# Two-layer early fusion on eight cores: expert gates multiplied behind the second layer, and the tokenizer's projections for attention issued together

**Profiler page.** How to read it: one execution, slowest core, us unless ns; L and a number is a source line. 1 busy time by engine, 2 the same in 40 slices (tenths; PEclk the granted TensorE clock), 3 DMA queues, 4 the chain that set the end, 5 groups by cost and what they waited for, 6 DMA issues and landing times. The chain is left out here.

```text
span 470.8 us, 8207 instructions; the slowest of 8 cores (465.3 to 470.8 us)
## 1 busy us (share of the span) xinstructions
PE 376.4 (80%) x2958; PEld 198.9 (42%) x2958; DVE 326.3 (69%) x652; ACT 260.5 (55%) x688; POOL 131.5 (28%) x97
## 2 busy tenths in 40 slices
PE   2597996915999988998899979982687677799995
PEld 1222222202656666575666657661423322333331
DVE  2548966725788979888998889979613834764552
ACT  2252215404789968996989868860254332254541
POOL 1392632501320045631369012725101101100000
PEclk9888578855799989999999989997599976979998
DMA  8963001990169004930189000000000004406200
GB/s 213 370 228 127 3 1 51 152 100 1 50 120 130 7 15 94 158 41 2 52 143 112 1 1 2 2 1 1 0 0 1 1 1 108 162 0 217 70 2 17
DMA packets 25260, 32.47 MB, mean 69 GB/s; under 512 B 3556, under 2 KB 22020, under 8 KB 24708
## 3 DMA queue, kind: packets, MB, share of 16 engines
q1 hardware_dynamic: 25220, 31.94, 32.1%
HBM read 26.77 MB, written 5.16 MB: 68 GB/s over the span
## 5 line engine op out<-in xcount | busy, mean ns | idle before, releaser
L1016 ACT ACTIVATE a_e<-a_s,a_nmx 128x384 f32<-128x384 f32 x192 | 111.4, 595 | 15.5 <-DVE a_nmx L1098 15.2
L1098 DVE TENSOR_REDUCE a_nmx<-a_s 128x2 f32<-128x768 f32 x96 | 91.2, 951 | 10.6 <-PE a_s L886 10.1
L896 PE MATMUL a_t<-w,a_e 128*128 128x128 f32 x576 | 87.0, 284 | 8.6 <-DVE a_dt L1126 7.0
L896 PEld LDWEIGHTS a_t<-w,a_e 128*128 128x128 f32 x576 | 68.8, 145 | 29.3 <-DVE a_dt L1126 11.4
L1126 DVE COPY a_dt<-a_t 128x384 f32<-128x384 f32 x96 | 51.8, 540 | 0.4 <-PE a_t L896 0.3
L1024 ACT COPY a_dt<-a_t 128x384 f32<-128x384 f32 x96 | 47.6, 496 | 7.0 <-PE a_t L896 6.8
L1797 DVE TENSOR_TENSOR k_gw<-k_gl,k_wb 128x768 f32<-128x768 f32 x32 | 30.2, 957 | 25.8 <-ACT k_gl L1743 22.5
L1743 ACT ACTIVATE k_gl<-k_l 128x768 f32<-128x768 f32 x36 | 28.9, 812 | 31.0 <-PE k_l L1654 30.9
L1016 ACT ACTIVATION_READ_ACCUMULATOR a_e<-a_s,a_nmx 128x1 f32 x192 | 41.6, 217 | 0.0
L886 PE MATMUL a_s<-n_ke,n_qe 96*128 96x384 bf16 x96 | 25.7, 353 | 16.8 <-SPq L810 11.8
L1654 PE MATMUL k_l<-k_hTr,w 64*128 64x384 f32 x144 | 35.2, 576 | 0.0
(11 more groups left out here) (352 smaller groups left out, 634.5 us busy)
## 6 DMA issues: line engine op xcount, KB each, us to landing
k_wb<-k_gates SPq DMA_DIRECT2D x16, 384.0 KB, 7.7
n_scratch<-n_parts SPq DMA_DIRECT2D x16, 288.0 KB, 2.9
w<-pack_dram SPq DMA_DIRECT2D x1, 3446.0 KB, 29.2
n_qe<-n_scratch SPq DMA_DIRECT2D x12, 192.0 KB, 7.2
n_ke<-n_scratch SPq DMA_DIRECT2D x12, 192.0 KB, 8.9
a_qe<-n_scratch SPq DMA_DIRECT2D x12, 192.0 KB, 7.2
a_ke<-n_scratch SPq DMA_DIRECT2D x12, 192.0 KB, 8.6
x_r<-x_dram SPq DMA_DIRECT2D x4, 512.0 KB, 9.6
```

The costliest lines, as they stand in the source:

```text
L896: mm = pe.transpose(t_ps[m][:, 128 * j:128 * j + 128], E[u % 3][:, m, 128 * j:128 * j + 128], W("ident"))
L1016: a = act.activation(E[u % 3][:, m, :], s_ps[u % 2][:, m, 0:L], ACT.Exp, bias=nmx[:, u % 4, m:m + 1], accum_out=Z[k][:, u, m:m + 1])
L1098: v.tensor_reduce(nmx[:, u % 4, :], s_ps[u % 2][:, :, 0:L], AX_X, ALU.max, negate=True).then_inc(s["mx"], 1)
```

**Timings so far.**

| what | before |
|---|---|
| median time of the slowest core | 473.42 us (lowest 473.13) |
| the profiled execution | 472.66 us, span 470.8 us on its slowest core |
| spans of the 8 cores | 465.3 to 470.8 us |
| TensorE, VectorE, ScalarE, GpSimd busy | 80%, 69%, 55%, 28% of the span |
| granted TensorE clock, mean of a core | 0.876 to 0.894 of full speed |
| multiplications by the gate on VectorE | 32 of 128x768, 957 ns each |
| Gelu on ScalarE | 36 of 128x768, 812 ns each |
| matmuls of first and second expert layer | 144 and 128 (and 16 of the shared one), 64x384 and 128x384 moving |
| packets of DMA under 2 KB | 22,020 of 25,260 |

**Reference program.**

```python
h = _L0_tok_ref(x, ...)                        # 256 tokens of 64 channels an image
h = jnp.concatenate([h, txt], axis=1)          # + 128 text tokens
h = h + _L0_attn_ref(_layernorm(h), ...)       # q, k: 16 half-heads of 16 channels
h = h + _L0_ffn_ref(_layernorm(h), ...)        # 4 experts, 2 chosen
h = h + _L1_attn_ref(_layernorm(h), ...)
h = h + _L1_ffn_ref(_layernorm(h), ...)

def _L1_ffn_ref(x, Wr, W1s, b1s, W2s, b2s, W1p, b1p, W2p, b2p):
    shared = gelu(x @ W1s + b1s) @ W2s + b2s
    rw = jax.nn.softmax(x @ Wr, axis=-1)
    topw, topi = jax.lax.top_k(rw, K)
    topw = topw / jnp.sum(topw, axis=-1, keepdims=True)
    mask = jnp.sum(jax.nn.one_hot(topi, E, dtype=topw.dtype) * topw[..., None], axis=-2)
    h = gelu(jnp.einsum('bsd,edf->bsef', x, W1p) + b1p)
    priv = jnp.einsum('bsef,efd->bsed', h, W2p) + b2p
    routed = jnp.einsum('bsed,bse->bsd', priv, mask)
    return shared + routed
```

**Modification.** Three things are changed.

- **Front of attention.** The columns of the q and k weights are permuted, so that a partition of the projected tile is (channel, half-head) instead of (half-head, channel). The scratch is laid out to match, and a load reads and writes for each partition two runs of 8 half-heads x 384 tokens of bf16 (6,144 bytes) where it had 16 runs of 768 bytes. Stores keep their runs of 768 bytes. This holds for all four images.
- **Tokenizer.** The front's eight steps get banks of their own and are issued together ahead of the last pair's value projections; the first two key projections are issued ahead of the queries.
- **Token stage.** The second layer takes the Gelu's output directly. Each expert's two halves go into one of three PSUM banks, VectorE multiplies the bank by the gate (128x384) and adds the product to a sum in SBUF (128x384). The expert biases go in with the last transposition, which becomes a matmul with the identity. y runs two units behind x instead of four, there are two PSUM slots of first-layer output instead of three, the ranking of the gates is split from the rest of the routing, and the list of steps is reordered. The gates are copied with four DMA issues a pair instead of eight, into a buffer for each pair.

```diff
-    front["scratch"] = nc.dram_tensor("n_scratch", (3, 2, 16, 16, L), BF16, kind="Internal").ap()
+    front["scratch"] = nc.dram_tensor("n_scratch", (3, 2, 2, 128, L), BF16, kind="Internal").ap()
...
-        sp.dma_start(scratch[:, t // 2, 8 * (t % 2):8 * (t % 2) + 8].rearrange("q m d n -> (m d) q n"), parts[:, t]).then_inc(in_dram[t // 2], 16)
+        sp.dma_start(scratch[:, t // 2, t % 2].rearrange("q p n -> p q n"), parts[:, t]).then_inc(in_dram[t // 2], 16)
...
         for g in groups:
             part = (Q_PARTS, K_PARTS)[side][g]
-            sp.dma_start((qe, ke)[side][16 * g:16 * g + 16, :, :], scratch[part, side].rearrange("m d n -> d m n")).then_inc(done, 16)
+            sp.dma_start((qe, ke)[side][16 * g:16 * g + 16, :, :].rearrange("d (c m) n -> d c (m n)", c=2),
+                         scratch[part, side].rearrange("c (d m) n -> d c (m n)", m=8)).then_inc(done, 16)
...
-        front_ps = [(ahead_ps, stats_ps)[j % 2] for j in range(len(FRONT))]
+        front_ps = [ahead_ps, stats_ps, misc, bps[0], bps[1], kv_ps[0], kv_ps[1], ahead_ps]
+        rest = [front["rest"][0], front["rest"][1], tb[0][0], tb[0][1]]
...
-                        if c >= 2:
-                            pe.wait_ge(s["e_rest"], c - 1)
...
                     if name == "vg":
-                        pe.wait_ge(s["e_rest"], min(c + 3, 4))
-                        wait_for(pe, s["e_val"], c - 1)
                         mm = pe.matmul(bank[:, :], hT[:, 128 * c:128 * c + 128], W("avg"), start=True, stop=True)
                     mm.then_inc(s["e_ps"], 1)
...
+                def keys(n, pair):
+                    if pair == 0:
+                        wait_for(pe, s["vs"], CH * n)
+                    if pair == 1:
+                        wait_for(pe, s["b_used"], CH * n)
+                    if pair >= 2:
+                        pe.wait_ge(s["tb"], HALF * n + pair - 1)
+                    project(wk, n, pair, (kv_ps, bps)[pair % 2]).then_inc(s["k_ps"], 1)
...
+                        if pair < HALF and (n > 0 or pair > 1):
+                            keys(n, pair)
                         if pair > 0:
                             pe.wait_ge(s["tb"], HALF * n + pair)
...
+                            if last:
+                                for j in range(len(FRONT)):
+                                    attention_front(j)
+                                pe.wait_ge(s["e_val"], 2)
                         else:
                             pe.wait_ge(s["vs"], CH * n + 2 * pair)
...
                             if last:
-                                for j in range(5):
-                                    attention_front(j)
+                                pe.wait_ge(s["e_rest"], 4)
                             else:
                                 patches(n + 1)
...
                 stats(0)
                 patches(0)
                 stats_back(0)
+                keys(0, 0)
+                keys(0, 1)
                 queries(0)
                 scores(0)
                 stats(1)
...
                 attention_front(1)
+                attention_front(2)
                 exponentials(1)
-                attention_front(2)
                 attention_mid(0)
                 attention_front(3)
+                attention_front(4)
                 attention_mid(1)
+                attention_front(5)
+                attention_front(6)
+                attention_mid(2)
                 values(1, 0)
-                attention_front(4)
-                attention_mid(2)
                 attention_mid(3)
+                attention_front(7)
                 for pair in range(1, HALF):
-                    attention_front(4 + pair)
                     values(1, pair)
...
                         attention_rest(1)
+                        attention_rest(2)
                     v.wait_ge(s["p1"], n + 1)
                     v.tensor_tensor(p2[:, :], p1[:, :], rp[:, :], ALU.mult).then_inc(s["p2"], 1)
                     if last:
-                        attention_rest(2)
                         attention_rest(3)
...
+NE, LAG = E1 + 1, 2
 EXPERT = (E1, *range(E1))
 UNITS = 2 * NE
-FIRST_LAYER, WEIGHTED, SECOND_LAYER = ([f"{step}{j}" for j in range(UNITS)] for step in "xmy")
+FIRST_LAYER, SECOND_LAYER = ([f"{step}{j}" for j in range(UNITS)] for step in "xy")
...
-    f_l10:1 g_ln:0 f_l11:1 g_hn:0 g_norm:0 f_l12:1 g_gate:0 r0_top:1 f_l20:1 g_out:0 r1_ln:0 f_l21:1 f_l22:1 r0_wt:1 f_pick:1 r1_hn:0
-    r1_norm:0 f_l3:1 r1_logits:0 r1_top:0 x0:0 x1:0 x2:0 r1_wt:0 f_out:1 g_ln:1 y0:0 x3:0 y1:0 g_hn:1 g_norm:1 m2:0 m3:0 g_gate:1 x4:0 m4:0 y2:0
+    f_l10:0 f_l11:0 r0_wt:0 r0_ln:1 f_l12:0 f_l20:0 f_l21:0 f_l22:0 r0_hn:1 r0_norm:1 f_pick:0 r0_logits:1 f_l3:0 f_out:0
+    f_l10:1 g_ln:0 r0_rank:1 f_l11:1 g_hn:0 g_norm:0 f_l12:1 r0_top:1 g_gate:0 f_l20:1 g_out:0 r1_ln:0 f_l21:1 f_l22:1 r0_wt:1 f_pick:1
+    r1_hn:0 r1_norm:0 r1_logits:0 f_l3:1 r1_rank:0 r1_top:0 x0:0 x1:0 r1_wt:0 f_out:1 g_ln:1
 """
-BESIDE = {5: "g_out:1 r1_ln:1", 8: "r1_hn:1 r1_norm:1", 9: "r1_logits:1 r1_top:1", 12: "r1_wt:1", UNITS + 6: "x_out:0"}
+BESIDE = {4: "g_hn:1 g_norm:1", 5: "g_gate:1", 6: "g_out:1 r1_ln:1", 9: "r1_hn:1 r1_norm:1", 10: "r1_logits:1 r1_rank:1 r1_top:1", 14: "r1_wt:1",
+          UNITS + 4: "x_out:0"}
...
 def token_order():
     order = CHAINS.split()
     tiles = [(j, p) for p in range(PAIRS) for j in range(UNITS)]
-    done = set(order)
-    for t in range(5, len(tiles) + LAG):
+    sums = {}
+    for p in range(PAIRS):
+        for i in range(NE):
+            late = 7 + i if p == 0 and 0 < i < 4 else 0
+            sums.setdefault(max(UNITS * p + 2 * i + 1 + LAG, late), []).append("m%d:%d" % (i, p))
+    for t in range(2, len(tiles) + LAG):
         if t < len(tiles):
             order.append("x%d:%d" % tiles[t])
-            if tiles[t][0] > 1:
-                order.append("m%d:%d" % tiles[t])
-        if t - LAG >= 0 and "y%d:%d" % tiles[t - LAG] not in done:
-            order.append("y%d:%d" % tiles[t - LAG])
-        order += BESIDE.get(t, "").split()
+        order.append("y%d:%d" % tiles[t - LAG])
+        order += sums.get(t, []) + BESIDE.get(t, "").split()
     order.append("x_out:%d" % (PAIRS - 1))
     return [(step, int(n)) for step, n in (x.split(":") for x in order)]
...
-        ftotal, xtotal = sb("ftotal", [128, L]), sb("xtotal", [128, L])
+        ftotal, xtotal = sb("ftotal", [128, L]), sb("xtotal", [128, PAIRS, L])
+        term = [sb(f"term{k}", [128, L]) for k in range(2)]
...
         gl = [sb(f"gl{k}", [128, PER, L]) for k in range(GL)]
-        gw = [sb(f"gw{k}", [128, PER, L]) for k in range(GW)]
-        wb = sb("wb", [128, E1, PER, L])
-        gates = nc.dram_tensor("k_gates", (PAIRS, E1, PER, L), F32, kind="Internal").ap()
...
+                        sp.dma_start(gates[p, i], wTf["r1"][32 * i:32 * i + E1, p, :]).then_inc(s["w_dram"], 16)
                     sp.wait_ge(s["w_dram"], 32 * p + 32)
-                    for e in range(E1):
-                        wait_for(sp, s["gw"], 2 * E1 * (p - 1) + 2 * e + 2 if p else 0)
-                        sp.dma_start(wb[:, e], gates[p:p + 1, e].broadcast_to([128, PER, L])).then_inc(s[f"wb{e}"], 16)
+                    for g in range(2):
+                        for i, rows in enumerate(HALVES):
+                            sp.dma_start(wb[rows, p, 4 * g:4 * g + 4], gates[p, i:i + 1, 4 * g:4 * g + 4].broadcast_to([64, 4, L])).then_inc(s[f"wb{p}{g}"], 16)
                 for p in range(PAIRS):
                     sp.wait_ge(s["o_used"], O_AT["x_out", p, 0] + 1)
...
-                        e, f = EXPERT[j // 2], j % 2
-                        if j < 2:
-                            used(pe, L_AT[FIRST_LAYER[j], n, 0])
-                        else:
-                            pe.wait_ge(s["gw"], 2 * E1 * n + j - 1)
-                        if j == 0:
-                            wait_for(pe, s["a_used"], n)
-                        src = gl[(UNITS * n + j) % GL] if j < 2 else gw[(2 * E1 * n + j - 2) % GW]
+                        e, f, at = EXPERT[j // 2], j % 2, NE * n + j // 2
+                        used(pe, L_AT[FIRST_LAYER[j], n, 0])
+                        if f == 0:
+                            wait_for(pe, s["a_used"], at - BANKS + 1)
                         for i, rows in enumerate(HALVES):
-                            mm = pe.matmul(a_ps[rows, 0:L], W("w2", 128 * e + C * f, C), src[:, i, :], start=(j == 0), stop=False)
+                            mm = pe.matmul(a_ps[at % BANKS][rows, 0:L], W("w2", 128 * e + C * f, C), gl[(UNITS * n + j) % GL][:, i, :],
+                                           start=(f == 0), stop=(f == 1))
                         mm.then_inc(s["x_l2"], 1)
-                        if j == UNITS - 1:
-                            used(pe, L_AT["r1_wt", n, 0])
-                            for i, rows in enumerate(HALVES):
```

(110 more changed lines are left out.)

16 lines of the change are left out of this document (4 added, 12 removed).

**Forecast.** It took key loads filling the DMA engines to bound the seam, and TensorE to set the token stage's pace from 420 us. Its sum was 473.4 - 8.4 - 1 - 7 + 0.5 = 456.5 us, range 450.5 to 464.

**Effect.** Change in run time: -2.6%.

The changed kernel takes 460.91 us (median, 460.43 to 462.69) against 473.42 us before, a ratio of 0.9735 with a 95% interval of 0.9712 to 0.9758. Medians and ratios in this document leave out slow executions, in which the cores of one die show a lower granted clock and the time is some per cent longer, as one of the four before, of 483.89 us. The profiled execution took 460.71 us, with a span of 458.9 us on its slowest core, core 2; it was 470.8 us on core 7 before.

The account below looks back on a forecast made before the run.

Parts of the forecast that it names:

- the seam between tokenizer and attention: Between VectorE's last tokenizer work and attention's start: longer runs land key loads earlier, taking 8.4 of 10.9 us away.
- the tokenizer: Tokenizer stage: value pairs no longer interleaved with the front, so it ends about 1 us sooner.
- the start of the last mixture: Token stage, 390 to 420 us: second layer no longer waits for gates' DMA or VectorE's multiplications, 7 of 11.5 us back.
- its end: End of the token stage: multiplication and addition in place of one copy cost about 0.5 us more.
- a chain of normalisations and a slow first stretch: Token stage, 390 to 420 us: normalisations in series and first slow matmuls keep what remains of 11.5 us after 7.
- the meeting of the engines: Between tokenizer and attention: what is left of the 10.9 us once loads land early, about 2.5 us by estimate.
- Attention, forecast unchanged: Attention, between the seam and the token stage: stays as it is.
- The rival of the forecast: Token stage: two first-layer slots and VectorE's sums stall TensorE like the gates; time near 467 us, no separate chance given.

**Why the prediction was right or wrong.**

The forecast was 456.5 us with a range of 450.5 to 464 and faster by over 2% as the likeliest case. Measured were 460.9 us after 473.4, 12.5 us or 2.65% faster. Direction and range hold. The forecast's own terms (8.4 us at the seam between tokenizer and attention, 1 us for the tokenizer, 7 us at the start of the last mixture, less 0.5 us at its end) add up to 15.9 us and so to 457.5 us; the 456.5 us are a slip of 1 us in the sum. By stages, the seam and the tokenizer gave 4.2 us where 9.4 were forecast, and the token stage 7.4 where 6.5 were. The shortfall lies at the seam.

**The main cause of the gain is that the second expert layer no longer waits for the gates, so that at the start of the last mixture TensorE has units to run and keeps its full clock.** The token stage went from 133.1 to 125.7 us on the median core, 7.4 of the 11.6 us that the stages show. The new token stage alone, on the kernel before, gives the same 125.7 us and a time of 463.95 us. With only the wait for the gates put back in the changed kernel, the token stage takes 132.2 us and the kernel 468.45 us: TensorE stands 5.26 us for the gates' DMA on one core (3.8 to 5.3 over the eight) and then runs four matmuls in 1.55 us that otherwise take 0.87, and the start of the mixture is longer by 4.8 us of idle time and 2.2 us of clock. In the kernel before the gates cost TensorE its time by a detour. Its idle time at the start of the mixture, 4.98 us on the profiled core, ended with the normalisations and not with the gates: the list of steps had the normalisations there, and the routed second-layer units, which could have stood beside them, were held until 399.39 us. The granted clock was 0.74 over this stretch. What the same freedom would give with the old order of steps isn't shown.

**The token stage, forecast 7 us for the start and 0.5 us lost at the end.** The mechanism was right. Both sizes were off, and that the errors nearly cancelled was luck. From the transposition of pair 0's gates over nine first-layer units 10.1 us went on the two profiled cores: 3.4 us of idle time and 6.7 us of work that now runs at 2.4 GHz, as the granted clock rose from 0.74 to 1.00. The forecast saw 11.5 us there and held back 4.5 of them for a chain of normalisations and a slow first stretch. That chain is now nearly covered by first- and second-layer units that need nothing from it: 1.55 us of idle time are left of 4.98. The losses were 3.1 us, not 0.5: 1.7 us because TensorE does more for each pair's output (twelve matmuls in 2.5 us for pair 0), and 1.4 us at the very end, where product, addition and output are in series. From the stage's first matmul to the end of the span the net was 7.1 us on the two profiled cores, against 6.5 forecast.

**The seam, forecast 8.4 us: this is the step that failed.** The forecast was that with long runs the loads would land ahead of the tokenizer's own work, and that nothing but the meeting of the engines would be left of 10.9 us. Seam and tokenizer together gave 4.2 us (attention starts at 108.4 us before and 104.2 after, medians of the cores), and with the scratch layout alone, 2.7 us. The parts, forecast to be ready earlier, were hardly so: the key loads are issued at 90.7 us instead of 91.5 (medians). Two readings behind the forecast were wrong.

- The forecast took the rate of the weights' load, 347 GB/s, for what long runs would give. With the scratch layout alone the kernel took 470.4 us, 2.7 us less than before, attention still started 7.7 us behind the tokenizer's own end, and from 92 to 101 us of one core the DMA moved 142 GB/s where it had moved 117. The runs of 768 bytes had not been the main limit. Each load wrote 16 neighbouring partitions, the weights' load all 128. With nothing changed but the partitions, each load to every sixth, the kernel before took 469.4 us (beside 474.2) and a key load landed after 4.1 us instead of 10.4 on one core (3.8 to 4.5 instead of 6.6 to 11.0 over the eight); with long runs as well, after 3.6 us.
- The forecast took the tokenizer's end from one core, 98.2 us. Over the eight cores it ends between 97.2 and 102.4 us, and the slowest core sets the time. Where the loads are out of the way, attention starts 2.4 to 2.5 us behind the tokenizer's own end, which was the estimate for the meeting of the engines. So with long runs and spread partitions in the kernel before, the start was still at 102.4 us (median), about 6 us sooner than before. With that tokenizer 8.4 us weren't to be had on the median core.

**The tokenizer, forecast 1 us sooner.** Its own work ends 1.6 us later (101.5 against 99.9 us, medians). In the profiles of the kernels with the old order this median varies from 98.6 to 101.0 us, so the size of the loss is uncertain; a gain is not seen. The value projections had been interleaved with the front. Issued behind it, they run at a granted clock of 0.50 on all eight cores, and a pair takes 3.92 us; before, at full clock, a pair and a projection of the front took 3.13 us together. Attention still starts 1.4 us sooner than with the old tokenizer in the changed kernel, as the key loads land sooner (5.1 to 7.9 us after their issue instead of 5.7 to 9.2). In time the two aren't separated: ratios to the kernel before of 0.9754 with the old tokenizer and 0.9735 with the new, with overlapping intervals. Why the clock stays low with this order is not settled. TensorE isn't idle there: on the profiled core it is busy for 15.73 us from 81.0 to 96.8, but with matmuls of 64x64 and 32x128 only, where the old order had 128x128 ones of the front between them. Whether that is the reason no run shows.

**Attention, forecast unchanged.** It is 227.9 us before and 228.1 after.

The rival of the forecast, two first-layer slots and VectorE's sums stalling TensorE, did not come: behind the stretch at the start TensorE is busy for all 45.4 us up to the last unit.

**What to carry to other kernels.**

A factor that is constant along the contraction can be multiplied in behind the matmul. That takes its producer, here a ranking and two DMA hops, off the path that feeds TensorE, and the price is a bank for each term and a longer tail. Look at what a stall costs beyond itself: here 6.7 of 10.1 us on the profiled core were work at half clock, not waiting. And look for what could have filled a gap, not only for what ended it: the idle time ended with normalisations, but other work, freed from the gates and put in a new order, took most of it away (4.98 us before, 1.55 after).

Before a slow DMA is given longer runs, compare its destination partitions with those of the fast one. Where the rows can be permuted freely, as in a sum over all of them, spreading a load over the partitions is one slice.

For a seam at which all engines meet, read both arrivals on every core, since the gain of removing one ends at the other.

**What the runs showed of the hardware.**

- Six loads of 192 KB (16 partitions, runs of 768 bytes) took 10.4 us from issue to landing into neighbouring partitions and 4.1 us into every sixth (medians of one core; 6.6 to 11.0 and 3.8 to 4.5 over the eight), with the same bytes and number of packets.
- With matmuls of 64x64 and 32x128 alone TensorE was busy 15.73 of 15.80 us and had a granted clock of 0.50 throughout; in the window from 85 to 100 us all eight cores have 0.50. At the start of the last mixture, after the change, it was busy 20.65 of 22.2 us and kept 1.00.
- The new token stage takes 125.7 us on the median core in two kernels whose attention starts nearly 4 us apart. The old one takes 133.1 us in the kernel before but 134.2 in the two with other partitions for the loads.
